# Feed-forward, norms, routing and sends run inside the attention steps, and the two attention layers alternate

**Profile.** The page is one execution under the profiler, slowest core; times in us unless marked ns, Lnnn a source line. Parts: engine busy times, 40 slices in busy tenths (PEclk is TensorE's granted clock), DMA queues, the critical chain, the costliest instruction groups (busy, mean ns, idle before and its releaser), DMA issues. The chain is left out here.

```text
span 900.9 us, 36067 instructions
## 1 busy us (share of the span) xinstructions
PE 771.8 (86%) x15646; PEld 662.5 (74%) x15646; DVE 575.7 (64%) x1274; ACT 545.5 (61%) x836; POOL 523.5 (58%) x899
## 2 busy tenths in 40 slices
PE   4899999999999999999999999858872790899940
PEld 3798889788888889898888988736662360899940
DVE  4678787887787777777776767624784740344424
ACT  4667677767677777877767677535772320466630
POOL 2446556566576656666576665532356776377760
PEclk9999999999999999999999999869986696899985
DMA  8629991013000100000000000000011111333329
GB/s 231 245 86 241 228 258 27 15 35 83 4 15 15 27 15 16 16 15 3 4 3 4 4 3 3 3 1 13 24 40 50 60 55 49 90 104 108 106 64 278
DMA packets 81723, 59.47 MB, mean 66 GB/s; under 512 B 5697, under 2 KB 76225, under 8 KB 81313
## 3 DMA queue, kind: packets, MB, share of 16 engines
q1 hardware_dynamic: 77024, 47.73, 19.9%
q0 software_dynamic: 4544, 9.45, 3.2%
HBM read 25.14 MB, written 29.92 MB: 61 GB/s over the span
## 5 line engine op out<-in xcount | busy, mean ns | idle before, releaser
L511 POOL TENSOR_TENSOR a_prob<-a_prob,a_rtotal 128x512 f32<-128x512 f32 x128 | 134.2, 1069 | 114.9 <-DVE a_rtotal L407 114.9
L411 DVE TENSOR_TENSOR a_o_lo<-a_pair,a_o_hi 128x1024 f16<-128x1024 f32 x64 | 78.3, 1224 | 78.9 <-ACT a_o_hi L328 78.7
L309 ACT ACTIVATE a_qT<-a_pair 128x1024 f32<-128x1024 f32 x64 | 65.6, 1025 | 102.0 <-PE a_pair L35 102.0
L319 ACT ACTIVATE a_prob<-a_prob 128x512 f32<-128x512 f32 x128 | 78.2, 630 | 37.5 <-DVE a_prob L397 37.4
L1110 POOL DMA_INDIRECT y_rows<-f_ys,f_xs x78 | 74.9, 961 | 37.7 <-issue 22.3
L248 PEld LDWEIGHTS a_pair<-a_pT,a_v 64*64 64x64 f32 x4096 | 65.9, 135 | 30.7 <-issue 30.7
L397 DVE TENSOR_TENSOR a_prob<-a_pair,a_top 128x512 f32<-128x512 f32 x128 | 82.4, 685 | 2.2
L394 DVE TENSOR_REDUCE a_top<-a_pair 128x16 f32<-128x1024 f32 x64 | 77.7, 1214 | 5.4 <-PE a_pair L225 5.4
L402 DVE TENSOR_REDUCE a_total<-a_prob 128x16 f32<-128x1024 f32 x64 | 77.4, 1209 | 1.4 <-ACT a_prob L319 1.4
L248 PE MATMUL a_pair<-a_pT,a_v 64*64 64x64 f32 x4096 | 74.7, 222 | 3.8 <-ACT a_pT L323 3.8
L225 PEld LDWEIGHTS a_pair<-a_kT,a_qT 64*64 64x64 f32 x4096 | 72.5, 135 | 6.5 <-issue 2.3
(11 more groups left out here) (219 smaller groups left out, 2562.8 us busy)
## 6 DMA issues: line engine op xcount, KB each, us to landing
rows<-a_blank SPq DMA_DIRECT2D x16, 1056.0 KB, 9.4
f_xs<-rows SPq DMA_DIRECT2D x39, 132.0 KB, 2.4
a_raw<-in_late SPq DMA_DIRECT2D x10, 256.0 KB, 3.1
c_all<-in_ctxT SPq DMA_DIRECT2D x1, 2048.0 KB, 12.4
x_gated<-in_x SPq DMA_DIRECT2D x4, 512.0 KB, 7.9
f_pay<-f_pay SPq DMA_DIRECT2D x8, 256.0 KB, 2.8
x_all<-y_rows SPq DMA_DIRECT2D x8, 256.0 KB, 4.8
c_all<-y_rows SPq DMA_DIRECT2D x8, 256.0 KB, 5.4
```

Of the source, the lines that this page charges most:

```text
L309: nc.scalar.activation(qT[:].rearrange("p c t -> p (c t)"), pair[n % 2].rearrange("p a n -> p (a n)"), ACT.Copy, scale=1.0 / WSCALE).then_ ...
L319: nc.scalar.activation(prob[:, n % 2, r], prob[:, n % 2, r], ACT.Exp, scale=SCALE).then_inc(exp_done, 1)
L411: nc.vector.tensor_tensor(o_lo[:].rearrange("p c b s -> p b c s"), pair[2].rearrange("p b (c s) -> p b c s", c=8), o_hi[:].rearrange("p c ...
L511: nc.gpsimd.tensor_tensor(p, p, rtotal[:, r].unsqueeze(2).to_broadcast([P, 8, S]), ALU.mult).then_inc(prob_done, 1)
```

**Timings so far.**

- median of 3 runs: 904.68 us (903.4 to 904.86)
- the profiled execution, its time: 902.67 us
- its span on the core: 900.9 us
- busy share: PE, PEld, DVE, ACT, POOL: 86%, 74%, 64%, 61%, 58%
- mean granted TensorE clock: 0.934

**Computes.**

```python
# 64 sequences of 64 tokens, width 128: 4096 tokens, 32 tiles of 128 tokens
def xattn(x, enc, ...):                       # 16 heads of 64
    x = layernorm(x + attention(x, x, mask, sa...), ln1)
    x = layernorm(x + attention(x, enc, mask, ca...), ln2)
    h = gelu(x @ fc1_w + fc1_b)               # 128 -> 512
    return layernorm(x + h @ fc2_w + fc2_b, ln3)

def experts(x, ...):                          # shared expert, and 8 experts, each token to its top 2
    scores, idx = top_k(sigmoid(x @ Wr.T + rb), 2)
    cw = (one_hot(idx, 8) * scores[..., None]).sum(-2)
    out = expert(x, shared)                   # silu(x Wg) * (x Wu) Wd
    for e in range(8):
        out = out + cw[..., e:e+1] * expert(x, e)
    return out

x = x + tanh(g_xattn) * xattn(layernorm(x), ctx)
x = x + tanh(g_ffn) * experts(layernorm(x))
```

**Patch.** One program in place of two: each engine has one list of steps, and one PSUM tensor of eight banks is shared by all. The layers alternate: eight sa tiles, then sa and ca in turn, then the last eight ca tiles. A ca tile in slot s goes through its feed-forward in step s+5 and s+6, the gate and the norms in s+7 to s+9, the router in s+10, and for every four tiles the routing in s+11 and the sends in s+12 and the steps that follow. The shared expert's groups stand in steps 64 to 73 and use Tanh in place of Silu; the loop over the 39 blocks is the same. A token's row in the HBM buffer of results is now p * 32 + n rather than n * 128 + p.

```diff
-JOB_STEP = 24
+JOB_STEP = 9
+JOB_ORDER = (EXP + 1,) + tuple(range(EXP + 1))
+LAG = 8
+ORDER = [("sa", t) for t in range(LAG)]
+for t in range(SLOTS):
+    ORDER += ([("sa", t + LAG)] if t + LAG < SLOTS else []) + [("ca", t)]
-BATCH = 2
-NQ, TQ = NG // BATCH, BATCH * TG
+TQ = TG
+NQ = SLOTS // TQ
...
+        y_ps, ff_ps, m_ps, s_ps = ps[:, 6, 0:P], ps[:, 6, P:2 * P], ps[:, 6, 2 * P:3 * P], ps[:, 6, 3 * P:4 * P]
+        t_ps, xt_ps, h_ps = ps[:, 7, 0:P], ps[:, 7, P:2 * P], ps[:, 7]
...
+        SHARED_STEP = {64: 0, 65: 1, 66: 2, 67: 3, 68: 4, 70: 5, 71: 6, 73: 7}
+        def at_stage(t, n):
+            return tile(t - n) if slot(t - n) and layer(t - n) == "ca" else None
+        def batch_at(t, n):
+            c = at_stage(t, n)
+            return c // TQ if c is not None and c % TQ == TQ - 1 else None
+        SEND_STEP = {CA_SLOT[n // TQ * TQ + TQ - 1] + 12 + n % TQ: n for n in range(SLOTS)}
...
-            y_view = yd[0:2 * TOK].rearrange("(j n p) d -> j p n d", j=2, p=P)
+            y_view = yd[0:2 * TOK].rearrange("(j p n) d -> j p n d", j=2, n=SLOTS)
...
         def _(pe):
...
+            def first(c):
+                pe.wait_ge(xc_lo_done, min(CA_SLOT[c] + 8, NS))
+                pe.wait_ge(xT_lo_done, c + 1)
+                for n in range(4):
+                    ins = mm3(nc, h_ps[:, n * P:(n + 1) * P], net.fc1_hi[:, n, :], net.fc1_lo[:, n, :], xT_hi[:, c % 2], xT_lo[:, c % 2])
+                ins.then_inc(h_full, 1)
...
+            for t in STEPS:
+                if slot(t):
+                    scores(t)
+                if slot(t + 1):
+                    projection_q(t + 1)
+                group_bank_free(t)
+                if slot(t - 2):
+                    project_out(t - 2)
+                turned_bank_free(t)
+                if slot(t + 2):
+                    turn(t + 2)
...
+                if slot(t - 1):
+                    turn_probs(t - 1)
+                if slot(t + 1):
+                    projection_k(t + 1)
+                    projection_v(t + 1)
+                if slot(t - 2):
+                    pe.wait_ge(added, t - 1)
...
+                if slot(t - 1):
+                    weighted(t - 1)
+                if t in SHARED_STEP:
+                    shared_gates(SHARED_STEP[t])
+                    if SHARED_STEP[t] > 0:
+                        shared_down_product(SHARED_STEP[t] - 1)
...
         def _(act):
+            def gelu(c):
+                act.wait_ge(h_full, c + 1)
+                for n in range(4):
+                    ins = nc.scalar.activation(h[:, c % 2, n, :], h_ps[:, n * P:(n + 1) * P], ACT.Gelu, bias=net.fc1_bias[:, n:n + 1],
+                                               scale=1.0 / WSCALE)
+                ins.then_inc(h_done, 1)
+            def load_exp_table():
+                nc.scalar.activation(warm[:], net.half_neg[:, 0:1], ACT.Exp)
+            def gate_tanh(u):
...
+                nc.scalar.activation(half_tanh[:, u % 2, :], ps[:, GATE[u % 2], :], ACT.Tanh, scale=0.5 / WSCALE).then_inc(silu_done, 1)
...
+                if slot(t - 2):
+                    out_high(t - 2)
+                c = at_stage(t, 6)
+                if c is not None:
+                    gelu(c)
+                if slot(t + 1):
+                    copy_q(t + 1)
+                if c is not None and slot(t):
+                    load_exp_table()
+                if slot(t):
+                    exponential(t, 0)
+                    exponential(t, 1)
...
         def _(dve):
...
+                if slot(t):
+                    totals(t)
+                if slot(t - 3):
+                    norm(t - 3)
...
...
         def _(pool):
...
+                if slot(t):
+                    probabilities(t)
+                if t in SEND_STEP:
+                    send(SEND_STEP[t])
```

More of the change, by code:

```diff
@@ L104, in attentions @@
+        scattered = [sem(f"scattered{n}") for n in range(YS)]
+        y_loaded, half_sum, summed, stored = [sem(f"y_loaded{n}") for n in range(NG)], sem("half_sum"), sem("summed"), sem("stored")
+        layer = lambda n: ORDER[n][0]
+        tile = lambda n: ORDER[n][1]
         order = [(p, w) for p in ("sa", "ca") for w in MATRICES]
         split_at = {("sa", "wq"): -4, ("sa", "wk"): -1, ("sa", "wv"): -1, ("sa", "wo"): 1,
-                    ("ca", "wq"): 6, ("ca", "wk"): 9, ("ca", "wv"): 12, ("ca", "wo"): 15}
+                    ("ca", "wq"): 4, ("ca", "wk"): 5, ("ca", "wv"): 6, ("ca", "wo"): 8}
@@ new lines, in batch_at, with written @@
+        def batch_at(t, n):
+            c = at_stage(t, n)
+            return c // TQ if c is not None and c % TQ == TQ - 1 else None
+        SEND_STEP = {CA_SLOT[n // TQ * TQ + TQ - 1] + 12 + n % TQ: n for n in range(SLOTS)}
+        def written(t):
+            return sum(sum(at_stage(k, n) is not None for n in (6, 9, 10)) + (batch_at(k, 11) is not None) for k in range(t + 1))
+        tiles = lambda g: slice(TG * g, TG * g + TG)
+        shared_unit = lambda g, half: 2 * g + half
+        block_unit = lambda b: 2 * NG + b
@@ L139, in _ @@
[L139 to L153, removed]
+            for t in STEPS:
+                if t in BLANK_STEP:
+                    blank_region(BLANK_STEP[t])
+                if t == 9:
+                    sp.wait_ge(w_lo, 8)
+                    for n in range(4):
+                        sp.dma_start(r[:, 8 * n:8 * n + 8], x_view[:, 8 * n:8 * n + 8]).then_inc(x_again[n], 16)
+                if (t - JOB_STEP) % 2 == 0 and 2 <= (t - JOB_STEP) // 2 + 1 < JOBS:
+                    load_late((t - JOB_STEP) // 2 + 1)
+                c = at_stage(t, 9)
+                if c is not None:
+                    copy_m(c)
@@ L154, in _ @@
+            sp.wait_ge(table_done, 1)
             for n in range(2):
                 sp.wait_ge(blanks[n], 32 * EXP)
+            sp.wait_ge(w2_lo, 2 * JOBS)
+            for n in range(3):
+                sp.wait_ge(sent[n], 32 * TQ * len(range(n, NQ, 3)))
+            for b in range(NB):
+                if b >= XS:
+                    sp.wait_ge(scattered[(b - XS) % YS], 32 * ((b - XS) // YS + 1))
+                    sp.wait_ge(row_turned, b - XS + 1)
+                row = sp.value_load(table[0:1, 1, b:b + 1], min_val=0, max_val=ROWS - BLK)
+                sp.dma_start(xs[:, b % XS], net.rows[bass.ds(row, BLK), :].rearrange("(s p) c -> p s c", p=P)).then_inc(row_in[b % XS], 16)
@@ L157, in _ @@
+            for n in range(YS):
+                sp.wait_ge(scattered[n], 32 * len(range(n, NB, YS)))
+            for g in range(NG):
+                for j in range(2):
+                    sp.dma_start(y_in[j][:, tiles(g)], y_view[j, :, tiles(g)]).then_inc(y_loaded[g], 16)
+            for g in range(NG):
+                sp.wait_ge(summed, g + 1)
+                sp.dma_start(out_view[:, tiles(g)], r[:, tiles(g)]).then_inc(stored, 16)
+            sp.wait_ge(stored, 16 * NG)
         @block.tensor
@@ L158, in _, with turned_bank_free, group_bank_free @@
         def _(pe):
+            def turned_bank_free(t):
+                if slot(t + 1) and t + 1 >= 0:
+                    pe.wait_ge(xc_lo_done, t + 2)
+                c = at_stage(t - 1, 5)
+                if c is not None:
+                    pe.wait_ge(h_done, c + 1)
+            def group_bank_free(t):
+                if 0 < t - 2 <= NS:
+                    pe.wait_ge(added, t - 2)
+                c = at_stage(t - 1, 9)
+                if c is not None:
+                    pe.wait_ge(mT_lo_done, c + 1)
+                q = batch_at(t - 1, 11)
+                if q is not None:
+                    pe.wait_ge(at_sum, q + 1)
+                q = batch_at(t - 1, 10)
+                if q is not None:
+                    pe.wait_ge(logit_done, q + 1)
+                c = at_stage(t - 1, 6)
+                if c is not None:
+                    pe.wait_ge(ff_added, c + 1)
@@ L161, in turn @@
                     pe.wait_ge(ident_ready, 1)
-                if n < SLOTS:
-                    pe.wait_ge(in_normed, n + 1)
-                else:
[L165 to L168, removed]
+                if layer(n) == "sa":
+                    pe.wait_ge(in_normed, tile(n) + 1)
+                else:
+                    pe.wait_ge(gained, SA_SLOT[tile(n)] + 1)
+                nc.tensor.transpose(t_ps, x_all[:, tile(n)], ident[:]).then_inc(turned, 1)
             def tokens(n, which):
-                if which == 1 and n >= SLOTS:
-                    return cc_hi[:, n % 4], cc_lo[:, n % 4]
+                if which == 1 and layer(n) == "ca":
+                    return cc_hi[:, tile(n) % 4], cc_lo[:, tile(n) % 4]
                 return xc_hi[:, n % 2], xc_lo[:, n % 2]
@@ new lines, in first, with second @@
+            def first(c):
+                if c == 0:
+                    pe.wait_ge(w2_lo, 2)
+                pe.wait_ge(xc_lo_done, min(CA_SLOT[c] + 8, NS))
[3 more added lines that the diff above has]
+                ins.then_inc(h_full, 1)
+            def second(c):
```

(169 more changed lines are left out.)

981 lines of the change are left out of this document (407 added, 574 removed).

**Estimate beforehand.** TensorE was taken to bound attention, latencies and sends the stretch behind it; that stretch's 190 us becomes 74 + 49 + 25 + 15 = 163, final reads save 4: about 874 us, 8 times in 10 between 848 and 898.

**Effect.** The kernel now needs 0.68% less time.

The changed kernel takes 898.0 us (median of 7 runs, 896.36 to 901.04) beside 904.68 us before. The ratio is 0.9932, with a 95% interval of 0.9912 to 0.9952: a gain of 6.7 us that is clear of the noise but, at 0.7%, counts as the same by a threshold of 2%. The forecast was a gain of 31 us. The profiled execution took 898.11 us, with a span of 895.6 us on the core.

What follows compares the result with a forecast made beforehand.

Steps and rivals of the forecast that it cites:

- the stretch behind attention: From the last attention step (about 578) to the first block: 190 us, claimed to become 163.
- 74 us for the feed-forward of 32 tiles: TensorE's products and transposes moved beneath attention: an estimate of 2.3 us for one tile, 74 us for 32.
- 49 us for the shared expert: The shared expert's 320 products on TensorE, at 130 in 20 us: 49 us.
- the last routing, sends and load: Before the first block: the last routing, its eight sends and the first load need some 25 us more.
- stalls take 15 us: Allowance of 15 us for ScalarE's thin margin in Gelu steps and routing that delays VectorE every eighth step.
- the final reads: At the kernel's end: final reads contiguous over four rows may save 4 us.
- The main mechanism: In attention TensorE sets the pace, about 8.5 us a step; moving other work beneath attention does not remove TensorE's share.
- sends alone from 672.38 to 760.62 us: Behind attention, before the change: the chain of waits runs through 64 sends at about 1.27 us each.
- routing delays VectorE every eighth step: In attention steps: routing holds VectorE up every eighth step; covered by the 15 us allowed for stalls.
- a thin margin: ScalarE in every second step: two table loads of 1283 ns and Gelu of about 3.6 us, mean load below TensorE's.

**Why the forecast of 31 us came out as 6.7.**

The forecast said: the stretch behind attention goes, TensorE pays for the work that moves (74 us for the feed-forward of 32 tiles, 49 us for the shared expert), the last routing, sends and load take 25 us, stalls take 15 us, and with 4 us from the final reads the kernel comes to 874 us. It gave a gain within 2% three chances in 100.

**The main mechanism held.** TensorE was the bound of the attention steps, so work that moves there is paid at its full rate. Undisturbed steps rose from 8.65 to 9.54 and 9.70 us, 1.94 us for each tile. With 8 of the 12 products of the first feed-forward projection and 3 of the 4 of the second left out, an undisturbed pair of steps fell from 19.23 to 18.49 us, after which ScalarE held one of the two. The sends did go under: 57 of the 64 stood on the chain of waits before, and only those of the last batch are left there. (The forecast read that chain as sends alone from 672.38 to 760.62 us; between the sends it also goes through two passes of gate and norm, 677.98 to 686.03 and 691.61 to 699.71 us.)

**The main cause of the small gain:** from the last score products to the first expert block, the stretch called the drain, the kernel won 82.8 us (195.2 to 112.4), and the 63 steps of attention grew by 78.6 us (555.4 to 634.0). Of those 78.6, about 48 are TensorE's products for the 25 tiles whose feed-forward lies wholly in these steps (25 times 1.94); such products were in the forecast. The other 30 are stalls and time at the lower clock.

**The term that failed is the 15 us of stalls; it measured about 60 us.** The forecast cut attention off 4.4 us behind the last scores and gave all that follows, up to the first block, 163 us. By that cut the growth of attention and the drain came to 78.6 + 112.4 - 4.4 = 186.6 us. Of these, 62 are the feed-forward on TensorE (32 times 1.94), about 36 the shared expert (8 groups of some 4.5 us), 21 the end from its last product in the drain (744.9 us) to the first block (766.1 us), and 67 are left: 30 in attention, 37 in the drain. Some 7 of the 37 are the attention products of the last tiles, for which the forecast's sum had no term; the other 60 are stalls and low clock.

- In attention, 18 us lie in the five steps that route a batch: 65.9 us in sum where five undisturbed ones take 47.7. The forecast had named this ("routing delays VectorE every eighth step") but not sized it: VectorE's routing takes 2.2 us ahead of the softmax, TensorE waits for it inside the step, 11.5 us in sum, and in three cases runs at 1.2 GHz for 3.41 us just after. With the routing moved behind the softmax work these five steps fell by 15.7 us and the clock stayed at 1.00, but the two steps behind each grew by 9.1 us in sum: VectorE had little time left. The kernel then took 886.3 us.
- The table loads were in the forecast as a thin margin. Without Gelu and its table loads undisturbed steps stay at 9.53 and 9.70 us, and the kernel takes 883.1 us, 15 us less: ScalarE does not set those steps, though it is busy for 9.64 us of the longer one, but it makes the late ones later (6.6 of the 10.6 us by which attention shortened lie in the routing steps).
- In the drain the forecast had TensorE's work back to back. TensorE waited 24 us there before the last shared product, for routing (8.4 us), for the norms, for Gelu and for the attention output, and ran at half clock for 17 us of it (from 688, 702 and 722 us on). With three quarters of the shared expert left out the drain shortened by 21 of an estimated 27 us of products: its products add to those waits more than they hide in them.

The two over-sized terms hid part of the miss: the feed-forward takes 62 us in place of 74, mostly since a transpose costs TensorE 0.11 us and not the 0.22 of a product, and the shared expert 36 in place of 49. The stretch from the first block to the end fell by 2.6 us in place of 4. The queue that issues the final reads stood on the chain of waits from 876.9 to 889.3 us before and only from 874.4 to 875.8 us after, but then VectorE's sums, 1.4 us for each group of four tiles, are the limit up to 891 us.

The alternation, which the forecast took for granted, is worth about 10 us: with all self-attention tiles first, the kernel took 905.5 us, a ratio of 1.0038 to the kernel before.

What stays open: some 12 us of the 30 in attention lie outside the routing steps. About 5 of them fall in the first 14 steps, ahead of any feed-forward. They show as short waits for VectorE, as gaps that the trace calls issue (13 us in all, 8 before) and as steps in which TensorE is busy for longer. No run took these apart.

**What to carry to other kernels.**

Work that moves under a loop whose steps one engine already fills costs that engine's full time, so the gain is at most the latency that it leaves behind. Before the sum is made, the slack of the second and third engine has to be read for the fullest step, not the mean one: here VectorE's mean of 80% between 300 and 400 us hid steps in which 2.2 us of routing had no room, and ScalarE's of 81% hid steps in which it was busy for 9.64 of 9.70 us. Where the last items pass through the new pipeline alone, its chains show again at the end, and a drain is the sum of its waits and its work unless something independent stands ready to fill it.

**What the runs showed of the hardware.**

**A GpSimd product holds VectorE's.** One instruction of VectorE that reads two SBUF operands, 0.352 us in the median, took 1.22 us and ended just behind GpSimd's product (timeline of the kernel after):

```profile
599.12 2.04 POOL L1075 TENSOR_TENSOR a_prob<-a_prob,a_rtotal 128x512 f32<-128x512 f32 x2 [0.58 <-DVE a_rtotal L776]
...
600.09 1.22 DVE L814 SCALAR_TENSOR_TENSOR f_z<-f_z,f_mv,gate_gain 128x128 f32<-128x128 f32 x1
```

With the routing moved behind the softmax work, pieces of VectorE's routing of 1.05 and 0.97 us (`f_one_hot`, `f_picked`) lay beside such a product, which ended at 284.13 us where the second of them ended at 284.18; this was so in one of five batches. The Trainium skill, "SBUF — State Buffer", section "SBUF: two separate sides", says that VectorE with two SBUF inputs and GpSimd share a port pair under an exclusive lock, and that the later one blocks; the two ends, 601.31 and 601.16 us, agree with that. In the attention steps VectorE's instructions that took over 0.1 us longer than the same instruction usually does (its lower quartile) lost 3.4 us in sum before the change and 12.6 us after it; that all of these met the lock is not shown.

**A table switch costs its load and little more.** The timeline of ScalarE in the kernel after:

```profile
589.35 1.02 ACT L621 ACTIVATE a_o_hi<-ps 128x1024 f16<-128x1024 f32 x1 [0.71 <-PE ps L400]
590.39 1.28 ACT L631 ACT_TABLE_LOAD   x1
591.68 1.14 ACT L631 ACTIVATE f_h<-ps,fc_bias 128x128 f32<-128x128 f32 x4
```

The load takes 1.28 us and stands between its neighbours with gaps of 0.02 us and less; the gap before it is 0.02 us for all the table loads of this trace behind the first. The Trainium skill, "ScalarE: Activation LUTs", section "What ACT_TABLE_LOAD costs", gives about 1283 ns for the load, which agrees, and a drain of about 1380 ns on top, which this trace does not show.
